# A decoder layer's mixing stage: order of turned transfers, and initial loads put behind the first turned rows

## The diff under test

SyncE now issues, in each half turn, the next rows' transfers first, then those of the weights, and the late rows' last. The contexts of the first two pieces are issued in half turn 0, behind the first turned rows. ScalarE issues the table `inv` and the bulk of x in half turn 1, once the first rows of stream 0 have landed. The last late rows of a stream wait until the ones before them have been read, and SyncE waits for all of them at the end.

```diff
--- before.py
+++ after.py
@@ -246,8 +246,6 @@
             sp.dma_start(x1[:, 0:QT, :], xv[:, 0:QT, :]).then_inc(s_x0, 16)
             sp.dma_start(fwd[:, :, :, :], d["fwd"]).then_inc(s_fwd, 16)
             sp.dma_start(x1[:, QT:2 * QT, :], xv[:, QT:2 * QT, :]).then_inc(s_x1, 16)
-            for u, st in enumerate(streams):
-                sp.dma_start(st.raw[:, :, :], cv[:, :, tokens(u, 0)]).then_inc(st.landed, 16)
 
             def turn(dst, xs, a, t, landed):
                 sp.dma_start_transpose(dst, xs[:, a, t, :]).then_inc(landed, 16)
@@ -259,14 +257,6 @@
                     if cb < NQ - 1:
                         sp.wait_ge(sw.c_lo, cb + 1)
                         sp.dma_start(sw.raw[:, :, :], cv[:, :, tokens(w, cb + 1)]).then_inc(sw.landed, 16)
-                if late:
-                    v, cl = late
-                    sl = streams[v]
-                    for a in range(2):
-                        sp.wait_ge((sl.ln2_hi, sl.ln2_lo)[a], cl + 1)
-                        for t in range(QT):
-                            at = (first_tile(v, cl) + t) * P
-                            turn(g.xT[:, a, :, at:at + P], sl.xs1, a, t, sl.xT_in[a])
                 if first:
                     x, cn = first
                     sn = streams[x]
@@ -284,6 +274,17 @@
                         for a in range(2):
                             sp.wait_ge((st.w_hi, st.w_lo)[a], QT * cf + t + 1)
                             turn(st.rowsT[:, a, :, t * P:(t + 1) * P], st.xs2, a, t, st.weights_in[a])
+                if late:
+                    v, cl = late
+                    sl = streams[v]
+                    for a in range(2):
+                        sp.wait_ge((sl.ln2_hi, sl.ln2_lo)[a], cl + 1)
+                        for t in range(QT):
+                            at = (first_tile(v, cl) + t) * P
+                            turn(g.xT[:, a, :, at:at + P], sl.xs1, a, t, sl.xT_in[a])
+                if is_turn(n, 0):
+                    for u, st in enumerate(streams):
+                        sp.dma_start(st.raw[:, :, :], cv[:, :, tokens(u, 0)]).then_inc(st.landed, 16)
 
             half_turns(sp, half)
 
@@ -293,6 +294,9 @@
             sp.wait_ge(streams[1].inverse, QT * NQ)
             load_weight(sp, g, 2, 0)
             load_weight(sp, g, 3, 0)
+            for u, st in enumerate(streams):
+                for a in range(2):
+                    sp.wait_ge(st.xT_in[a], 16 * QT * (NQ - u))
 
         @block.gpsimd
         def _(pool):
@@ -317,6 +321,8 @@
                     v, cl = late
                     sl = streams[v]
                     pool.wait_ge(sl.ln2_hi, cl + 1)
+                    if cl == NQ - 1:
+                        pool.wait_ge(sl.xT_in[1], 16 * QT * cl)
                     pool.tensor_tensor(sl.xs1[:, 1, :, :], sl.xn[:, :, :], sl.xs1[:, 0, :, :],
                                        ALU.subtract).then_inc(sl.ln2_lo, 1)
                 if first and not is_turn(n, 0):
@@ -398,7 +404,17 @@
                                          bias=offset[:, o + t:o + t + 1], scale=rstd[:, o + t:o + t + 1])
                 ins.then_inc(done, 1)
 
+            def load_rest():
+
+                for a in range(2):
+                    act.wait_ge(streams[0].rows_in[a], 16 * QT)
+                act.dma_start(inv[:, :, :, :], d["inv"]).then_inc(s_inv, 16)
+                xv = d["x"].rearrange("b s d -> (b s) d").rearrange("(t p) d -> p t d", p=P)
+                act.dma_start(x1[:, 2 * QT:, :], xv[:, 2 * QT:, :]).then_inc(s_x, 16)
+
             def half(n, front, back, late, first):
+                if is_turn(n, 1):
+                    load_rest()
                 if back:
                     w, cb = back
                     sw = streams[w]
@@ -417,6 +433,8 @@
                     sl = streams[v]
                     normalise(n, late, 0, sl.ln2)
                     act.wait_ge(sl.ln2, cl + 1)
+                    if cl == NQ - 1:
+                        act.wait_ge(sl.xT_in[0], 16 * QT * cl)
                     act.activation(sl.xs1[:, 0, :, :], sl.xn[:, :, :], ACT.Copy).then_inc(sl.ln2_hi, 1)
                 if front:
                     act.wait_ge(st.powered, cf + 1)
@@ -468,10 +486,6 @@
                     act.wait_ge(st.scaled, cf + 1)
                     act.activation(g.cT[:, 0, :, tokens(u, cf)], st.raw[:, :, :], ACT.Copy).then_inc(st.c_hi, 1)
 
-            act.wait_ge(s_x0, 16)
-            act.dma_start(inv[:, :, :, :], d["inv"]).then_inc(s_inv, 16)
-            xv = d["x"].rearrange("b s d -> (b s) d").rearrange("(t p) d -> p t d", p=P)
-            act.dma_start(x1[:, 2 * QT:, :], xv[:, 2 * QT:, :]).then_inc(s_x, 16)
             half_turns(act, half)
 
         @block.vector
```

## The program it belongs to

```python
def _L0_attn_ref(x):                    # called with _layernorm(x)
    xh = x[:, None]
    f = jnp.fft.rfft(xh, axis=-1)
    corr = jnp.fft.irfft(f * jnp.conj(f), n=L, axis=-1)
    weights, delay = jax.lax.top_k(corr, int(math.log(L)))      # 6 of 512
    tmp_corr = jax.nn.softmax(weights, axis=-1)
    idx = (init_index[None, None, None, None, :] + delay[..., None]) % L
    pattern = jnp.take_along_axis(xh[:, :, :, None, :], idx, axis=-1)
    return jnp.sum(pattern * tmp_corr[..., None], axis=-2)[:, 0]

x = x + _L0_attn_ref(_layernorm(x))
x = x + _L0_xattn_ref(_layernorm(x), ctx_4096, mask, fside, Wq, Wk, Wv, Wo)  # 32 heads of 128
x = x + _L0_ffn_ref(_layernorm(x), gate, up, down)                       # 4 bit weights, 512-1376-512
```

## Where the time went without the edit

| what | value |
|---|---|
| time, median of 3 (lowest, highest) | 1999.65 us (1996.74, 2004.07) |
| profiled execution: its time, its span | 2005.52 us, 2003.7 us |
| TensorE busy over the span | 1904.2 us (95%) |
| VectorE, ScalarE, GpSimd busy | 67%, 35%, 18% |
| first 20 us: TensorE busy, DMA share, GB/s | 0.00 us, 0.93, 335 |
| 80 to 100 us: TensorE, VectorE busy of 20 us | 16.10, 16.31 |
| 260 to 280 us (attention stage): TensorE busy of 20 us | 20.00 |
| granted clock of TensorE over the span | 0.988 |

### Its profile

How to read it: one execution, slowest core, us unless ns; L and a number is a source line. 1 busy time by engine, 2 the same in 40 slices (tenths; PEclk the granted TensorE clock), 3 DMA queues, 4 the chain that set the end, 5 groups by cost and what they waited for, 6 DMA issues and landing times. The chain is left out here.

```text
span 2003.7 us, 37756 instructions
## 1 busy us (share of the span) xinstructions
PE 1904.2 (95%) x16112; PEld 1063.6 (53%) x16112; DVE 1341.8 (67%) x2439; ACT 707.6 (35%) x1155; POOL 361.2 (18%) x254
## 2 busy tenths in 40 slices
PE   3888799999999999999999999999999998899998
PEld 2655455565555555556555565555655554334343
DVE  4888556666666676666666666765666657788876
ACT  3666223333232323233232323232332322454454
POOL 1343200000000001000010000010000001466665
PEclk8999899999999999999999999999999999999999
DMA  6444421222212121322212121312212112110100
GB/s 178 87 95 78 102 67 40 75 64 53 73 43 73 39 78 39 91 67 49 73 44 78 39 73 41 76 34 63 64 22 69 27 22 48 64 27 17 43 11 33
DMA packets 260105, 118.27 MB, mean 59 GB/s; under 512 B 214368, under 2 KB 245856, under 8 KB 259680
## 3 DMA queue, kind: packets, MB, share of 16 engines
q1 hardware_dynamic: 258240, 111.65, 22.5%
q10 hardware_dynamic: 1696, 4.19, 0.6%
HBM read 75.16 MB, written 7.08 MB: 41 GB/s over the span
## 5 line engine op out<-in xcount | busy, mean ns | idle before, releaser
L94 PE MATMUL out_ps<-wo_split,headsT 128*128 128x512 f16 x1536 | 353.6, 382 | 5.4 <-DVE x L1052 3.3
L94 PE MATMUL proj_ps<-cT,wk_split 128*128 128x512 f16 x1536 | 345.2, 382 | 5.8 <-DVE qT L1004 5.8
L94 PE MATMUL proj_ps<-xT,wq_split 128*128 128x512 f16 x1536 | 343.3, 380 | 3.7 <-DVE wq_split L996 3.7
L94 PE MATMUL proj_ps<-wv_split,cT 128*128 128x256 f16 x3072 | 346.5, 273 | 0.0
L94 PEld LDWEIGHTS proj_ps<-wv_split,cT 128*128 128x128 f16 x3072 | 295.5, 98 | 36.7
L810 POOL TENSOR_TENSOR bias<-bias,mask 128x512 f32<-128x512 f32 x64 | 85.8, 1342 | 1045.3 <-DMA bias<-in_fside_Bx32xSxS 1045.3
L94 PEld LDWEIGHTS proj_ps<-cT,wk_split 128*128 128x128 f16 x1536 | 150.8, 98 | 190.2 <-issue 6.9
L94 PEld LDWEIGHTS proj_ps<-xT,wq_split 128*128 128x128 f16 x1536 | 150.4, 98 | 186.1 <-DVE wq_split L996 4.2
L94 PEld LDWEIGHTS out_ps<-wo_split,headsT 128*128 128x128 f16 x1536 | 140.5, 98 | 189.4 <-DVE x L1052 44.8
L1004 DVE SCALAR_TENSOR_TENSOR kT<-proj_ps,kT 128x512 f16<-128x512 f32 x128 | 88.5, 691 | 197.4 <-ACT kT L930 197.4
L1376 PE MATMUL group_ps<-xT,gu_int 128*128 128x512 f16 x704 | 185.2, 383 | 15.2 <-DVE part L1473 12.2
(11 more groups left out here) (126 smaller groups left out, 1998.1 us busy)
## 6 DMA issues: line engine op xcount, KB each, us to landing
bias<-in_fside_Bx32xSxS SPq DMA_DIRECT2D x64, 256.0 KB, 2.9
room<-in_L_xattn_Wq SPq DMA_DIRECT2D x16, 512.0 KB, 4.0
room<-in_L_xattn_Wk SPq DMA_DIRECT2D x16, 512.0 KB, 5.0
room<-in_L_xattn_Wv SPq DMA_DIRECT2D x16, 512.0 KB, 6.0
room<-in_L_xattn_Wo SPq DMA_DIRECT2D x16, 512.0 KB, 6.7
gu_raw<-in_gu_q SPq DMA_DIRECT2D x11, 512.0 KB, 4.5
out<-x SPq DMA_DIRECT2D x16, 256.0 KB, 2.0
x<-in_x ACTq DMA_DIRECT2D x1, 3072.0 KB, 18.5
```

Of the source, the lines that this page charges most:

```text
L94: mm = eng.matmul(out, lhs(a, k), rhs(b, k), start=(first and n == 0 and m == 0), stop=(last and n == end and m == len(PASSES) - 1))
```

## Forecast, written ahead of the run

TensorE is 95% busy, except in the mixing stage, bound by a chain through ScalarE, VectorE, SyncE's queue and TensorE. 6.7 + 3.3 = 10.0 us off 1999.65 gives 1989.65, rounded to 1990 us, range 1984 to 1997.

## Timing with the edit

The kernel now needs 0.51% less time.

The changed kernel takes 1992.59 us (median of 13 runs, 1987.15 to 1995.95), the kernel before 2003.72 us on the same chip (13 runs, 1996.74 to 2005.93). The ratio is 0.9949 with an interval of 0.9940 to 0.9958: about 2003.72 x 0.0051 = 10.2 us are gone; the two medians lie 11.1 us apart, inside the 8.4 to 12.0 us of that interval. The profiled execution has a span of 1989.1 us at a granted clock of 0.990, after 2003.7 us at 0.988. These two spans are 14.6 us apart, more than the medians: the profiled execution before was one of the longer ones (2005.52 us) and the one after one of the shorter ones (1990.93 us). Of the difference, 10.13 us were there when the attention stage began; what made the other 4.5 us was not tried.

The account below looks back on a forecast made before the run.

Parts of the forecast that it names:

- The start: At the kernel's start, the last of the first four turned transfers lands at 17.8 us with the bulk behind: 6.7 us gained.
- the deferred loads come in time: Early mixing stage: the 5 MB put behind should be there before the inverse table and later rows of x are needed.
- The steady turns: Mixing stage: next rows leave about 2.2 us earlier; about every second of seven half turns gives 1.1 us: 3.3 us.
- The way to the slower side: Mixing stage: late transfers not landed before their source is overwritten; seven half turns lose some 2 us each, about 2004 us.
- the half per cent bound: Whole kernel: the sum lies on 0.5%; chance of faster by over 0.5% 0.47, within 0.5% 0.49, slower 0.04.

## Looking back

### Why the prediction was right, and which term was mis-sized

The main cause, outright: the kernel is 10.2 us faster because the first turned rows no longer share the DMA engines with 3 MB of x (TensorE starts at 18.08 instead of 24.50 us, 6.4 to 7.0 us of lead before the order of the transfers can matter), and because turned transfers that feed TensorE are no longer issued behind those that nobody waits for (another 3.2 us by the end of the mixing stage). Three kinds of turned transfers share SyncE's queue in a half turn, one round of the mixing stage: the next rows and the weights, which feed TensorE, and the late rows, which only the attention stage reads. Lead means how much earlier than in the kernel before a transform starts, in the profiled executions. With the loads put behind and the old order the kernel was 0.40% faster, with the new order and the old loads 0.21%, with both 0.51%.

**The start, foretold as 6.7 us.** The last of the first four turned transfers was to be issued at 15.3 us and to land at 17.8. It was issued at 15.3 us and landed in 2.5; TensorE started at 18.08, so the gain measured 6.42 us. The lead was 6.95 us at the transform of 66.03 us, where the late rows had not yet begun. With only the bulk of x put off and the contexts and the table left in front, TensorE started at 18.16 us and the time was the same (ratio 0.9949 to the kernel before), so of the 5 MB that the change puts behind, putting off 3 MB is enough. The contexts and the table in front were no trouble there, as they were done before the last of these four transfers was issued at 15.4 us. The forecast left out one part of the way to 24.50 us: x did not only slow the turned rows. It also slowed the contexts, which stood ahead of them in SyncE's own queue: their second piece landed 15.4 us after its issue, at about 18.4 us, and 11.6 us after it with x put off. Whether the contexts put off alone would have gained anything was not tried. The Trainium skill, DMA: Bandwidth & Descriptors, section Queues, rings and completion order, says that each DMA engine takes turns between the queues that have work for it, a packet at a time. The trace agrees: from 10 to 20 us of the kernel before, ScalarE's queue moved 2.80 MB in 1238 packets and SyncE's, first with contexts and then with the turned rows, 0.93 MB in 1237.

**That the deferred loads come in time.** They did: the step for which the inverse table is needed came 6.8 us earlier (28.71 against 35.48 us) and waited for VectorE, as before, not for the table; no wait for the later rows of x appears.

**The steady turns, foretold as 1.1 us in every second of seven half turns, 3.3 us.** The reasons were that the next rows leave earlier and so TensorE's wait for them shrinks, while VectorE, nearly without gaps, lets only a part through. The first reason and the pattern of every second half turn held; the mis-sized factor is the 1.1 us, for which VectorE was held responsible. It did not bind: VectorE was busy for 20.43 of 22.77 us in a half turn before and for 18.57 of 20.91 us after. Half turns that took 22.77, 21.15, 22.76 and 21.61 us took 20.92, 20.91, 20.90 and 21.28: 1.85 us in every second one, and 0.2 to 0.3 in the others. In the first of these the wait for the next rows of 1.71 us had gone whole and nothing had come in its place. Of the two that gained little, the first had no wait for the next rows to lose; in the other that wait of 0.99 us went, but the wait for the weights grew from 0.80 to 1.61 us. The count of seven was off too: late rows are issued in seven half turns, but only five of them have next rows as well. By the transform that started at 154.32 us before, the lead had grown by 11.23 - 6.95 = 4.3 us, not the 2.2 that two such half turns would have given. Then, in the profiled execution, one half turn took 23.52 instead of 21.99 us: TensorE had waited 2.19 us for the weights, the granted clock of the next 10 us was 0.83, and a transform of 48 matmuls took 7.07 instead of 5.40 us. The kernel with only the order changed had the same slow transform in the same half turn. So 10.13 - 6.95 = 3.2 us were left at the first matmul of the attention stage. The term's total of 3.3 us was met by two deviations that cancel: a larger gain and a loss that was not in the sum; that the total came out right is luck. The kernel with the new order and only x put off had no such slow transform in its profiled execution, and its lead at the attention stage was 10.85 us.

**The way to the slower side**, that late transfers would not have landed when ScalarE and GpSimd overwrite their source one half turn later, did not come true: no wait for them is in the trace. The slack was indeed small: the last late transfer of one half turn was issued at 89.3 us and had landed by 93.0 (at most 3.7 us later), and GpSimd overwrote its source from 94.01 us on. The queue had another way to lose time. With the late rows issued behind the next rows but still ahead of the weights, the weights left 5.0 us later, a half turn grew from 20.9 to 26.9 us, and the kernel took 0.69% longer than the kernel before. The late rows can wait, and the weights cannot.

**The time.** 10.0 us were foretold and 10.2 measured. The predicted 1990 us stood on a median of 1999.65 us for the kernel before; 13 runs gave 2003.72, and the changed kernel 1992.59 us, 2.6 us over the forecast. That the change lies on the half per cent bound was right: the ratio's interval is 0.9940 to 0.9958.

### What to carry to other kernels

A large copy does not need to be in front of a small transfer in the same queue to delay it: here it ran in another engine's queue, slowed what stood ahead of the small transfers in theirs and then these themselves, and 2.5 us to landing became 9.8. Put off what will still be running when the critical transfers are to land; here 2 MB that were done 3 us after the first of them was issued could stay where they were. In a queue that several consumers share, order the transfers by who waits for them, and check each position alone: next rows first gained with the late rows last, and with the late rows in the middle the kernel was slower than before.

### What the runs showed of the hardware

A transform of 48 matmuls takes 5.40 us at the full clock of 2.4 GHz. Behind a wait of TensorE of 2.19 us in the changed kernel and of 2.06 us with the order alone it took 7.07 us both times, and behind waits of 3.67 to 5.46 us in the kernel with the late rows in the middle 6.87 to 8.09 us, while behind waits of 1.22 us in the changed kernel and of 1.99 us with the loads alone put behind it took 5.40. These windows show, behind their start, end and length, the busy us (and instructions) of TensorE, its weight loads, VectorE, ScalarE and GpSimd, then the granted clock (the number before the DMA share, as a share of full speed; the levels are 1.0 for 2.4 GHz and 0.5 for 1.2 GHz, and a mean lies between); first the changed kernel:

```profile
143.00:150.00 7.00, 5.49 (x50) 4.59 (x47) 6.61 (x19) 4.56 (x12) 4.18 (x2) 1.00 0.43 77
150.00:160.00 10.00, 9.32 (x60) 6.65 (x60) 6.21 (x18) 5.55 (x8) 4.95 (x3) 0.83 0.52 118
```

and the kernel with the late rows in the middle:

```profile
80.00:92.00 12.00, 6.54 (x55) 5.34 (x54) 8.60 (x29) 7.75 (x16) 5.45 (x3) 0.83 0.60 97
92.00:100.00 8.00, 8.00 (x55) 5.85 (x53) 3.48 (x6) 2.28 (x3) 3.67 (x2) 0.82 0.19 55
```

So a wait cost more than its own length: 1.67 us (7.07 - 5.40) on top of 2.19. The Trainium skill, TensorE: Matmul & The Clock Gate, section Part 1: The HAM clock gate, says that the clock is set by how busy the array has been of late. The trace agrees in that the slow transforms here stand behind the longer waits; the changed kernel's wait was 2.19 us in that one half turn and 1.1 to 1.6 in the four before it. There the weights' transfers began 0.03 us behind the half turn's first transform and took 6.20 us to issue; in the three half turns ahead of it they began 0.34 to 0.35 us before the first transform and took 5.58 to 6.00 us. Why they came later was not tried.

Issuing a turned transfer is not free of the traffic either: an issue took 1.33 to 3.99 us in the first rows of the kernel before, beside the bulk of x, and 5.23 / 4 = 1.31 us in the changed kernel.
